# Spread value bias loaded by two DMAs, and a new order of all engines, in an attention and six-layer transformer kernel

**Profile.** How to read it: one execution, slowest core, us unless ns; L and a number is a source line. 1 busy time by engine, 2 the same in 40 slices (tenths; PEclk the granted TensorE clock), 3 DMA queues, 4 the chain that set the end, 5 groups by cost and what they waited for, 6 DMA issues and landing times.

```text
span 302.7 us, 7502 instructions; the slowest of 8 cores (299.1 to 302.7 us)
## 1 busy us (share of the span) xinstructions
PE 277.1 (92%) x2796; PEld 192.4 (64%) x2796; DVE 226.2 (75%) x540; ACT 215.0 (71%) x527; POOL 132.5 (44%) x137
## 2 busy tenths in 40 slices
PE   7999999788799999999998999989999999989973
PEld 6565574357675567665686655867557765567872
DVE  2267637975679996689976889866999669998456
ACT  2479935974669885589867698856998559796453
POOL 9400083994007763057840278701676206783000
PEclk9999999899999999999999999999999999999998
DMA  7999400069100434602548006373042300283000
GB/s 141 297 283 276 170 0 2 0 150 280 25 3 0 104 105 121 245 2 57 164 122 256 2 0 173 108 193 127 0 112 75 89 2 0 55 261 76 2 0 17
DMA packets 17894, 31.00 MB, mean 102 GB/s; under 512 B 2881, under 2 KB 4673, under 8 KB 17858
## 3 DMA queue, kind: packets, MB, share of 16 engines
q1 hardware_dynamic: 17712, 30.48, 35.9%
q10 hardware_dynamic: 146, 0.04, 0.1%
HBM read 19.37 MB, written 0.13 MB: 64 GB/s over the span
## 4 chain that ended last, share of the span: by engine, by line
PE 64%; DVE 19%; ACT 9%; issue 4%; DMA 1%; POOL 1%; DVEq 0%; SPq 0%; ACTq 0%
PE psT L730 9%; PE psA L715 5%; PE psC L790 4%; PE psC L724 4%; PE psA L754 4%; PE psB L773 4%; PE psC L805 3%; DVE arena L1174 3%; PE psA L799 3%; DVE n L1182 3%; PE psC L730 3%; DVE arena L1176 3%; PE psC L632 3%; PE psB L715 3%; PE psB L799 2%
## 5 line engine op out<-in xcount | busy, mean ns | idle before, releaser
L561 POOL TENSOR_TENSOR arena<-arena 128x512 f32<-128x512 f32 x48 | 60.9, 1275 | 64.7 <-DVE arena L1176 64.7
L572 POOL TENSOR_TENSOR arena<-arena,rn 128x512 f32<-128x512 f32 x48 | 50.0, 1044 | 31.5 <-DVE rn L1193 30.6
L730 PE MATMUL psT<-ident,arena 128*128 128x128 f32 x288 | 42.3, 276 | 0.4 <-DVE arena L1222 0.3
L730 PEld LDWEIGHTS psT<-ident,arena 128*128 128x128 f32 x288 | 33.0, 141 | 14.4 <-issue 8.9
L856 ACT ACT_TABLE_LOAD x25 | 32.1, 1283 | 3.0 <-DVE arena L1030 2.6
L964 ACT COPY kT<-psT 64x512 f32<-64x512 f32 x48 | 27.9, 581 | 4.8 <-PE psT L730 4.6
L1182 DVE TENSOR_REDUCE n<-arena 128x8 f32<-128x512 f32 x48 | 31.2, 676 | 0.0
L715 PE MATMUL psA<-wqkv,XS 128*128 128x512 f32 x48 | 26.2, 629 | 0.3 <-DVE XS L1154 0.3
L724 PE MATMUL psC<-wqkv,XS 128*128 128x512 f32 x48 | 25.6, 616 | 0.0
L947 ACT ACTIVATE arena<-psA 128x512 f32<-128x512 f32 x24 | 14.4, 599 | 15.2 <-PE psA L715 14.2
L715 PE MATMUL psB<-wqkv,XS 128*128 128x512 f32 x48 | 25.2, 606 | 0.0
(11 more groups left out here) (122 smaller groups left out, 596.6 us busy)
## 6 DMA issues: line engine op xcount, KB each, us to landing
wqkv<-wqkv_dram SPq DMA_DIRECT2D x36, 256.0 KB, 4.9
Vw<-arena SPq DMA_DIRECT2D x72, 128.0 KB, 2.4
rest<-rest_dram SPq DMA_DIRECT2D x12, 256.0 KB, 5.7
rest<-rest_dram SPq DMA_DIRECT2D x6, 341.0 KB, 7.0
Vw<-arena SPq DMA_DIRECT2D x24, 64.0 KB, 2.1
rest<-rest_dram SPq DMA_DIRECT2D x6, 192.0 KB, 3.8
scales<-scales_dram SPq DMA_DIRECT2D x1, 768.0 KB, 12.0
arena<-vw_dram SPq DMA_DIRECT2D x2, 256.0 KB, 7.0
```

What stands on the lines that cost most here:

```text
L561: nc.gpsimd.tensor_tensor(qs[t][j], qs[t][j], qc[t][j % 2], ALU.add).then_inc(added[t], 1)
L572: nc.gpsimd.tensor_tensor(heads(qs[t][j]), heads(qs[t][j]), rn[t][:, HALF_HEADS * j:HALF_HEADS * j + HALF_HEADS].unsqueeze(2) .to_broadcas ...
L730: mm = nc.tensor.transpose(bank[:, 128 * c:128 * c + 128], source[:, 128 * c:128 * c + 128], ident[:, :])
```

**Timings so far.**

- time, median of 2 runs: 304.58 us (303.96 to 305.21)
- the profiled execution, its own time: 304.44 us
- its span on the slowest core: 302.7 us (299.1 to 302.7 over the cores)
- TensorE (PE) busy: 277.1 us, 92%
- VectorE (DVE) busy: 226.2 us, 75%
- ScalarE (ACT) busy: 215.0 us, 71%
- GpSimd (POOL) busy: 132.5 us, 44%
- HBM read: 19.37 MB

**Reference program.**

```
x = layernorm(x + attention(x))          # 16 heads of 64, q, k, v with biases
                                         # softmax over the queries (axis=2)
for i in range(6):
    s = shift_tokens(x)                  # half of the features from the token before
    q, k, v = split(s @ Wqkv[i])
    q, k = rotary(l2norm(q)*q_scale[i]), rotary(l2norm(k)*k_scale[i])
    x = local_attention(q, k, v, window=32) @ Wo[i] + x
    s = shift_tokens(x)
    a, gate = split((layernorm(s)*g + b) @ W1[i] + b1)
    x = (a * gelu(gate)) @ W2[i] + b2 + x
x = layernorm(x_in_of_the_layers + x)
```

**Change tried.** The bias is loaded spread over the partitions by two DMAs of 256 KB each, and the matrix product, its zeroed row and the two copies are gone. GpSimd's clearing is split and interleaved with the making of the rotary tables, which no longer wait for the first attention. Loads and calls of the first attention are in a new order, and every beat of the layers' tables is new.

```
-        def spread_vb(h):                                  # TensorE
-            pe.wait_ge(vb_in, 16)
-            nc.tensor.matmul(psAB[1][h][:, :], warm[:, :], vb_row[:, HALF * h:HALF * h + HALF], start=True, stop=True).then_inc(vb_spread, 1)
-        def store_vb(h):                                   # ScalarE
-            act.wait_ge(vb_spread, h + 1)
-            nc.scalar.copy(vb[:, HALF * h:HALF * h + HALF], psAB[1][h][:, :]).then_inc(vb_stored, 1)
+        def load_vb(h):                                    # SyncE
+            sp.dma_start(vb[:, HALF * h:HALF * h + HALF], d["vb"][HALF * h:HALF * h + HALF].partition_broadcast(PARTS)).then_inc(vb_in[h], 16)
```

The loads of SyncE, after x (const 0 to 3 are centre, ident, band, rotary):

```
-  qkw 0, 1; values 0; qkw 2, 3; lw; values 1; const 0, 1, 2, 3
-  wqkv(0, 0..5); rest(0, 0..3); scales; wqkv(1, 0..5); rest(1, 0..3)
+  qkw 0, 1; values 0; qkw 3; vb 0; wqkv(1,0); qkw 2; values 1; wqkv(0,1)
+  rest(1,2); rest(1,0); vb 1; wqkv(0,4); wqkv(1,5); wqkv(0,0); rest(0,1)
+  wqkv(1,4); const 3; const 1; rest(0,3); wqkv(0,3); wqkv(1,3); scales
+  wqkv(1,2); wqkv(0,5); rest(1,3); rest(1,1); wqkv(1,1); const 0
+  wqkv(0,2); const 2; lw; rest(0,0); rest(0,2)
```

VectorE around the cast of the constants (`halve_consts` waits for all four constants, as before):

```
 ...
             recip1_head(2, 1)
-            max_head1(3, 0)
             scale_v1(2, 1)
-            halve_consts()
-            recip1_head(3, 0)
-            max_head1(3, 1)
             store_v1(3)
-            max_head1(4, 0)
-            scale_v1(3, 0)
+            recip1_head(3, 0)
+            halve_consts()
             recip1_head(3, 1)
+            max_head1(4, 0)
+            scale_v1(3, 0)
             max_head1(4, 1)
             scale_v1(3, 1)
...
```

TensorE in the first attention:

```
-  project1(0) spread_vb(0) project1(1) score_pair1(0) values1(0) project1(2)
-  spread_vb(1) values1(1) project1(3) score_pair1(1) score_pair1(2) project1(4)
-  values1(2) context1(0) score_pair1(3) context1(1) project1(5) values1(3)
-  score_pair1(4) project1(6) context1(2) score_pair1(5) context1(3) project1(7)
+  project1(0) project1(1) values1(0) score_pair1(0) score_pair1(1) project1(2)
+  values1(1) project1(3) project1(4) values1(2) project1(5) project1(6) values1(3)
+  context1(0) score_pair1(2) score_pair1(3) context1(1) score_pair1(4)
+  context1(2) score_pair1(5) context1(3) project1(7) context1(4)
...
```

GpSimd:

```
-            for buffer in (XS[:, :, 0:1], XR[:, :, 0:1], kT[0][:], kT[1][:], Vw[0][:], Vw[1][:]):
-                last = nc.gpsimd.memset(buffer, 0.0)
-            last.then_inc(cleared, 1)
-            pool.wait_ge(consts_in, 16 * 4)
-            pool.wait_ge(scales_in, 16)
-            pool.wait_ge(vs1, 2 * PAIRS)
-            for l in range(LAYERS):
...
+            clear_values(0)
+            make_tables(0)
+            clear_keys(0)
+            make_tables(1)
+            make_tables(2)
+            clear_edges()
+            clear_values(1)
+            make_tables(3)
+            make_tables(4)
+            clear_keys(1)
+            make_tables(5)
```

A part of the tables of beats (stage 0 is the first layer, stage 1 layers 2 to 5, stage 2 the last; in each stage tile 0, then tile 1):

```
 PROJECT_QK = (
-    ((-7520, -4536, -1416, -1240), (-6672, -3968, -1848, -1000)),
-    ((-8, 56, 1176, 1208), (320, 440, 712, 1280)),
-    ((24, 208, 1136, 1176), (368, 512, 616, 760)))
+    ((-9355, -8744, -2034, -1117), (-7484, -3497, -2556, 77)),
+    ((-546, -521, 858, 1245), (195, 464, 579, 1831)),
+    ((-725, -617, 1154, 1219), (380, 385, 1398, 1665)))
...
```

More of the change, by code:

```diff
@@ L98 @@
-    ((4024, 5440), (4096, 5008)))
+    ((2477, 3000), (2090, 3284)),
+    ((4549, 5083), (4149, 4576)),
+    ((5190, 5902), (4357, 4996)))
 PV = (
-    ((2840, 3456), (3416, 5672)),
-    ((4824, 5416), (5296, 5680)),
-    ((4896, 6856), (4528, 5464)))
+    ((2884, 3723), (2823, 4731)),
+    ((4820, 5650), (4360, 4967)),
+    ((5813, 7237), (4863, 5726)))
 TURN_C = (
-    ((3288, 4128), (5520, 5824)),
-    ((5000, 5784), (5456, 5984)),
-    ((5664, 7432), (5104, 6776)))
+    ((3208, 4190), (3315, 5281)),
@@ L107 @@
+    ((5633, 5951), (4700, 5271)),
+    ((6686, 7395), (5185, 6205)))
 WO_AT = (
-    ((3592, 4432), (5856, 6400)),
-    ((5968, 6072), (6264, 6376)),
-    ((7888, 8792), (6800, 7112)))
+    ((3736, 4381), (5734, 6045)),
+    ((5964, 6332), (6093, 6132)),
+    ((7253, 8096), (6269, 6378)))
 CENTRE = (
-    (5160, 6840),
-    (7424, 6736),
-    (9240, 7368))
+    (4698, 6472),
+    (6602, 6411),
+    (8814, 7126))
 TURN_XN = (
-    (6208, 7296),
-    (7616, 6968),
-    (9824, 7920))
+    (5201, 6987),
@@ L119 @@
+    (6655, 6966),
+    (9484, 8656))
 UP = (
-    ((6808, 7672), (7488, 7592)),
-    ((7688, 7696), (7760, 7800)),
-    ((10176, 10344), (8512, 8848)))
+    ((5313, 5383), (7149, 7357)),
+    ((6779, 6833), (7196, 7261)),
+    ((9805, 11226), (9466, 9906)))
 DOWN = (
-    (7872, 7832),
-    (7904, 7928),
-    (12360, 10784))
+    (6104, 7961),
+    (7179, 7898),
+    (12404, 11436))
 SQUARE = (
[3 rows of a table removed]
[3 rows of a table added]
 STORE_V = (
-    ((-4448, 328), (-3984, -1512)),
-    ((792, 2160), (560, 3000)),
-    ((904, 2144), (1576, 2488)))
+    ((-9762, -626), (-3943, -2899)),
@@ L135 @@
+    ((1357, 3240), (930, 1945)),
+    ((2231, 2931), (1521, 2599)))
 STORE_QK = (
[3 rows of a table removed]
[3 rows of a table added]
 EXP = (
-    ((1600, 3448), (2752, 3160)),
-    ((4016, 4872), (3944, 4800)),
-    ((4904, 5832), (4480, 6976)))
+    ((-552, 3682), (2092, 3833)),
+    ((4124, 4963), (3590, 3786)),
+    ((4956, 6401), (5132, 7058)))
 STORE_P = (
-    ((2200, 3648), (2912, 4664)),
-    ((4384, 5488), (4640, 5280)),
-    ((5496, 8152), (5912, 7736)))
+    ((1712, 3935), (3739, 4339)),
+    ((4342, 5237), (3683, 4201)),
+    ((5991, 8221), (5403, 8676)))
@@ L147 @@
 STORE_C = (
-    ((4208, 4808), (4992, 6048)),
-    ((5792, 6192), (5408, 5896)),
-    ((9232, 10728), (8408, 8512)))
+    ((4041, 5805), (4890, 4916)),
+    ((5727, 5774), (4310, 5272)),
+    ((8245, 12224), (10006, 10171)))
 SQUARE_DEV = (
-    (5280, 6384),
-    (6352, 6384),
-    (10864, 10376))
+    (6065, 6870),
+    (5981, 6718),
+    (12479, 10541))
 GELU = (
-    (6712, 7136),
-    (7240, 7376),
-    (13464, 11496))
+    (6360, 7988),
+    (6329, 8292),
+    (12969, 10865))
 ROTATE = (
[3 rows of a table removed]
[3 rows of a table added]
@@ L177 @@
-    ((5872, 6408), (5136, 5672)),
-    ((4296, 5624), (3368, 5240)))
+    ((3561, 4802), (3828, 5723)),
+    ((6110, 6778), (5144, 5562)),
+    ((4879, 5974), (3683, 4334)))
 NORM_CTX = (
-    ((3792, 4440), (5376, 5592)),
-    ((5920, 6504), (5560, 5792)),
-    ((4904, 6544), (3912, 5440)))
+    ((4061, 4932), (5268, 5814)),
+    ((6550, 6985), (5490, 5753)),
+    ((5787, 6396), (4312, 4633)))
 RESID = (
-    (5168, 6120),
-    (6968, 6136),
-    (7816, 6016))
+    (5835, 6033),
+    (7167, 6007),
@@ L187 @@
+    (7286, 6600))
 NORMAL = (
-    (6288, 7136),
-    (7704, 7080),
-    (8912, 7904))
+    (6338, 6411),
+    (7642, 6380),
+    (9821, 8520))
 GAIN = (
-    (7304, 7440),
-    (7736, 7560),
-    (9248, 8448))
+    (6686, 6564),
+    (7772, 6482),
+    (10429, 8668))
 HIDDEN = (
-    (7696, 7864),
-    (8048, 7928),
-    (10920, 9096))
+    (7585, 6723),
+    (7900, 6746),
+    (11173, 9174))
 OUT = (
-    (7808, 8472),
-    (8049, 8088),
-    (11448, 10504))
+    (7933, 7259),
+    (7929, 6896),
@@ L203 @@
+    (11529, 10943))
 ADD = (
[3 rows of a table removed]
[3 rows of a table added]
 SCALE_QK = (
[3 rows of a table removed]
[L211 to L214, removed]
[3 rows of a table added]
+LAST_CENTRE = (8437, 6948)
+LAST_SQUARE_DEV = (7320, 5219)
+LAST_NORMAL = (10642, 10926)
+LAST_SUM = (5163, 3666)
 GUARD = (
-    ((-4864, 2856), (-3840, 3576)),
-    ((-280, 1128), (1048, 2096)),
-    ((-776, 880), (2904, 6800)))
+    ((-6050, -1842), (-1103, 2456)),
+    ((-1254, 401), (-40, 825)),
+    ((-2259, 1318), (4487, 8845)))
 GUESS_NORM = (
-    ((-3280, -1056), (-3568, 592)),
-    ((528, 1672), (1344, 2360)),
-    ((648, 2000), (200, 3200)))
+    ((-3712, -1769), (-3464, -532)),
+    ((850, 2739), (1313, 2437)),
+    ((511, 2926), (1965, 2874)))
@@ L223 @@
 LOAD_EXP = (
-    (-368, -7440),
-    (848, -1136),
-    (12600, 8528))
+    (-33, -4531),
+    (-1230, -14252),
+    (-6601, -3089))
 LOAD_GELU = (
-    (9280, -5560),
-    (7800, -2376),
-    (13256, -1080))
+    (10460, -4778),
+    (6330, -4070),
+    (12396, 509))
 NORM_STEPS = (
[3 rows of a table removed]
[3 rows of a table added]
 DEV_STEPS = (
[L236 to L239, removed]
+    ((6072, 6112, 6149), (6191, 6249, 6292)),
@@ L240 @@
+    ((7437, 7597, 7612), (6191, 6195, 6253)),
+    ((9053, 9335, 9624), (7644, 7681, 8065)))
+LAST_DEV_STEPS = ((6726, 6969, 7785), (8260, 9459, 10837))
 LAY_OUT_V = (
-    (16, 4240),
-    (-840, 488),
-    (-3960, 11656))
+    (-1530, 856),
+    (-4560, -6671),
+    (-12378, -6999))
 CROSS_V = (
[L245 to L249, removed]
+    1038,
+    -6740,
+    -6946)
+LOAD_REST = (-12668, -12447, -4539, -4657)
@@ L463, in _, with load_x, load_lw, load_const @@
         def _(sp):
-            sp.dma_start(xT, d["x"]).then_inc(x_in, 16)
+            def load_x():
+                sp.dma_start(xT, d["x"]).then_inc(x_in, 16)
```

(227 more changed lines are left out.)

212 lines of the change are left out of this document (55 added, 157 removed), and 48 rows, old and new, of tables (ADD, NORM_STEPS, ROTATE, SCALE_QK).

**Outcome.** New time over old: 1.0612, so slower.

| | before | after |
|---|---|---|
| time, median over all runs | 306.14 us (10 runs) | 329.43 us (11 runs, 322.04 to 334.21) |
| ratio of undisturbed runs | | 1.0612, 95% interval 1.0521 to 1.0703 |
| the profiled execution, its own time | 304.44 us | 327.93 us |
| spans of the eight cores | 299.1 to 302.7 us | 311.7 to 326.1 us |

The kernel became slower by 6.1%, some 18.6 us by the ratio.

What follows compares the result with a forecast made beforehand. The first attention was taken as bound by TensorE's nearly gapless chain of waits, now stalled by VectorE's late band; TensorE was nearly always busy in the layers. 304.6 + 6.3 - 2 = 308.9 us, range 300 to 315.

Steps and rivals of the forecast that it cites:

- The mechanism of the first attention: First attention: VectorE, in order, waits for the late band before its cast, delaying the maximum TensorE's scores of pair 5 need.
- the 2.57 us of TensorE saved on the bias: First attention: two bias products, 1.71 and 0.86 us, leave TensorE's chain, but the saving lies ahead of VectorE's wait and vanishes.
- The landing time: Queue of loads: about 8.15 MB ahead of or with the band, in at about 31.3 us by the rates before.
- the size, plus 6.3 us, for the first attention: End of the first attention: at about 47.8 us instead of 41.5, as pair 5's scores start at about 34.2 us.
- The length of the stall: VectorE before its cast of the band in the first attention: stands from about 24 to 31.3 us.
- The rate of the loads: First loads: rates of the 1.5 us slices before, summed to place the band's landing at about 31.3 us.
- 2 us given back by the layers: Six layers: the new order takes back an estimated 2 us of TensorE's idle time, chiefly in the first layer.
- the sign: Whole kernel: slower, 308.9 us from 304.6; chances slower by over 2% 0.38, within 2% 0.5, faster by over 2% 0.12.

**Why the prediction missed.**

**The main cause.** The kernel is 6.1% slower mainly because SyncE issues the first loads in a new order, in which small inputs that are needed early stand behind weights that are needed late. With the first loads alone put back, the changed kernel stands at 1.0254 of before in place of 1.0612: 3.6%, about 11 us, and the end of the first attention moves by the same 11.3 us. The strongest single item is the 64 KB band mask: moved late in the kernel before, with the centre matrix and nothing else, it cost 4.3% (303.58 to 316.83 us). The other 2.5% or so are the new order of the calls in the first attention and the new beats of the layers. The new beats alone, on the kernel before, gave 1.0265, and 1.0035 with SyncE's put back, so in the layers too it is SyncE's order that costs.

Where the loss lies is seen at the first residual sum, which ends the first attention. Medians of the eight cores, one profiled execution each, in us:

| kernel | ratio | first residual sum | from there to the end |
|---|---|---|---|
| before | 1 | 39.2 | 260.8 |
| changed | 1.0612 | 55.5 | 263.5 |
| changed, first loads as before | 1.0254 | 44.2 | 264.6 |
| changed, centre and band in the middle of the loads | none | 46.6 | 262.8 |
| before, centre and band late | 1.0431 | 50.8 | 261.1 |
| before, spread bias alone | 0.9994 | 38.3 | 260.4 |
| before, all new beats | 1.0265 | 39.3 | 265.3 |
| before, new beats without SyncE's | 1.0035 | 41.0 | 261.4 |

**The mechanism of the first attention was right.** The prediction said that VectorE, which casts the band between the maxima of two pairs of heads, would stand for it and hold up TensorE. The trace showed VectorE waiting for the band's load (6.45 us on the slowest core) and TensorE idle for 7.2 to 11.3 us in one piece behind it. The prediction also said that the 2.57 us of TensorE saved on the bias would vanish in that wait. They brought nothing, but not only for that reason: the bias change alone, with no such wait, ended the first attention only 0.9 us earlier (ratio 0.9994), as TensorE then waited for projection weights.

**The landing time was in part luck.** The prediction summed the rates of before to 8.15 MB and read 31.3 us; its rows reach 8.15 MB at 32.0 us. With only centre and band moved, about 7.95 MB were ahead of the band or were the band, the sum gives about 31.5 us, and it landed at 31.9. In the changed kernel it landed at 30.7 to 33.3 us on four cores, but at 36.2 to 37.9 on the other four.

**The step that failed first: the size, plus 6.3 us, for the first attention.** The residual sum behind it came 16.3 us later at the median of the cores. Five terms were missing.

- The length of the stall was read on one core. The cast began at 24.16 us there, the latest of the eight; the median was 21.8 us. With only centre and band moved, the cast came 10.3 us later on the median core, in place of about 7.
- The work behind a stall was priced at the pace before it. With only centre and band moved, TensorE idled nearly 9 us, and was then granted 0.50 of its clock, where it had 1.00; eight context products took 1.97 in place of about 1.0 us. There the cast came 10.3 us later and the sum 11.6 us later; the 1.3 us between them contain that. In the changed kernel the same happened twice on the slowest core: also at 15 to 20 us, behind a wait of 3.6 us for projection weights (the clock is the last number but two):

```profile
15.00:20.00 5.00, 5.00 (x11) 3.25 (x11) 0.76 (x2) 1.89 (x8) 0.00 (x0) 0.50 0.84 208
```

- The rate of the loads was taken over from before. Half of the cores sagged to 86 to 108 GB/s around 10 us. The same sag, to 78 and 85 GB/s on two cores, stands in the kernel before with the spread bias alone, and on no core of the kernels without spread loads. On the slowest core VectorE's first values waited for the bias until 11.9 us and TensorE for displaced projection weights until 14.7 us. With the band moved early again the sum was still 7.5 us late.
- The new order of the calls in the first attention was put at nothing. With the first loads put back the sum was still 5.0 us late. About 1.8 us of this go with a lower granted clock on the chip of that run, 0.83 to 0.90 from 16 to 31 us on six cores: a kernel with the first attention and first loads of before came 1.8 us late there too. About 3.2 us are left. TensorE waited 3.9 to 6.1 us for scaled values, and not at all before. Which call is to blame was not isolated.
- GpSimd, whose tables start at the moment the band lands, was left out. On the slowest core the cast took 3.49 us beside it, 2.8 us more than alone.

**The step that failed second: 2 us given back by the layers.** It was argued from idle slices of TensorE, without reading what the new tables order. All new beats on the kernel before cost 8 us (ratio 1.0265). The new order puts weight loads just ahead of the moves of values, in one queue: in one stretch these moves took 4.8 us from issue to landing in place of 2.4, and TensorE waited 6.2 us for values, against none before. That the queue is the reason is argued from these rows; that SyncE's order costs the time is shown, as with its old order the ratio was 1.0035. The compute engines' own new order is nearly neutral, as the page's 277.1 busy of 302.7 us had suggested. In the changed kernel itself the part behind the first attention grew by 2.7 us on the median core, 4.9 us on the slowest cores compared: a loss again, but smaller than the 8 us.

**Where both errors point.** The forecast of 308.9 us had the sign right and its range ended at 315. Replacing the two terms by what the traces measured, +16.3 us for the first attention and +2.7 for the layers, gives 304.6 + 19.0 = 323.6 us, next to 304.6 x 1.0612 = 323.2 us. The effects of the single changes do not simply add: the first loads, 11 us, and the new beats, 8 us, would already be 19 without the 3.2 us of the new order of calls.

The Trainium skill, page DMA: Bandwidth & Descriptors, section Queues, rings and completion order, says that on each DMA engine the descriptors of a ring are consumed in ring order, and that SyncE owns one ring on each of the 16 engines. The case agrees: before, the band was issued at 6.32 us and landed 7.2 us later, at about 13.5; with 5.5 MB of other loads put ahead of it, it landed at 31.9 us.

What stays open: why the spread loads slow some cores and not others, and what share of the 11 us of the first loads is theirs (the changed kernel was not run without them); which of the reordered calls costs the 3.2 us; why the new beats cost less in the changed kernel than in the kernel before; and what of the 7 us of SyncE's order in the layers is beyond the 3 us of shorter waits for values.

**What to carry to other kernels.**

In a queue filled at the start with megabytes of weights, the place of a load is its arrival time: before moving anything, write for each load the bytes ahead of it beside the instruction that needs it first, small constants included. An instruction of an engine in strict order that waits for a late load stops everything behind it, so a cast that nobody needs yet belongs behind the critical work or its input at the head of the queue. Price a stall on the median core and with the slower clock behind it. A load that spreads a small row over all partitions can slow the loads behind it even where its own price is not seen. And look in steady stages for weight loads issued just ahead of small transfers on which a product waits.

**What the runs showed of the hardware.**

The cast of the band, fp32 to bf16, took 0.69 us alone and 1.75 or 3.49 us beside GpSimd, according to how many GpSimd instructions ended before it did (one and two). Timelines of the changed kernel, core 3 (GpSimd; VectorE's cast ran from 38.00 to 41.49 us):

```profile
37.91 1.30 POOL L597 TENSOR_TENSOR tables<-rotary,scales 128x512 f32<-128x512 f32 x1 [34.53 <-DMA band<-band_dram]
39.15 1.80 POOL L588 MEMSET kT<- 128x2048 f32 x1
40.91 2.97 POOL L597 TENSOR_TENSOR tables<-rotary,scales 128x512 f32<-128x512 f32 x2
```

On core 5, GpSimd and then VectorE:

```profile
31.73 1.30 POOL L597 TENSOR_TENSOR tables<-rotary,scales 128x512 f32<-128x512 f32 x1 [28.36 <-DMA band<-band_dram]
32.98 2.35 POOL L588 MEMSET kT<- 128x2048 f32 x1
```

```profile
31.83 1.75 DVE L1095 CAST band_h<-band 128x1024 bf16<-128x1024 f32 x1
```

On core 3 the cast ended 0.54 us after the clearing of kT (40.95 us), on core 5 0.55 us after the table (33.03 us), and there it was the clearing that took 2.35 in place of 1.80 us. One waits for the other's whole instruction. The Trainium skill, page SBUF — State Buffer, section Who interferes with whom, describes this as an exclusive lock on a port pair shared by the two engines, taken by casts in a two-port mode and held for the whole instruction; the rows agree with that.

The two spread DMAs, 256 KB each out of 2 KB of HBM, cost no measurable time with the other loads as before (0.9994). But the rate of the loads fell on some cores while they were under way: to 78 and 85 GB/s on two cores there, to 86 to 108 on four cores of the changed kernel, where the first was issued at 3.04 us and used at 11.88 us on the slowest core. In four kernels without them no core fell under 172 GB/s between 6 and 16.5 us. Whether it comes from eight cores reading at once, or from many reads of one small place, was not tested.
